# The low one-hots of a count in two halves, and four scatter groups moved to an earlier stage

## The chip, the core and the metric

The kernel runs on one core of a Trainium2 chip. The metric is device time in microseconds: the median over runs of the whole program. TensorE (PE), VectorE (DVE), ScalarE (ACT), GpSimd (POOL) and SyncE (SP) run side by side and wait for each other through semaphores.

## What is computed

One layer of a graph network on 6250 nodes with 256 features and 206250 edges of the first list (100000 pairs in both directions and a loop per node), and 131072 edges of a second list for a router. Cut to what matters here:

```python
xn = layernorm(x)
neigh_mean = segment_sum(xn[src], dst) / max(degree, 1)        # per node
gnn = normalize(relu(concat([xn, neigh_mean]) @ W + b))
x = x + gnn + linear_attention(xn)                             # folded into one matrix
# router: graph attention over the second edge list, on layernorm(x)
e = leaky_relu(a_src[src] + a_dst[dst])
alpha = exp(e - segment_max(e, dst)) / segment_sum(...)
scores = layernorm(segment_sum(h[src] * alpha, dst))
out = x + sum over the best 2 of 4 experts of gate * mlp(layernorm(x))
```

## The kernel before

Nodes are 49 blocks of 128. The program is a row of stages, each a block of one instruction list per engine, with a barrier behind it. Three stages matter.

The main stage (lines 1016 to 1261) does two jobs at once. The first is the neighbour sum. The first edge list is sorted by destination; for a pair of blocks (25 pairs) the sources of each of 128 nodes and 64 slots are split into a high part (the source's block) and a low part (its row). DVE turns both into one-hots (`onehots`, through the helper on line 62): per set, one low one-hot of 16 x 128 columns and two high ones of 16 x 50 on 64 partitions each. A pair has eight sets, and two buffers `u`. PE multiplies low by high, eight small matmuls per group (`build`, 16 groups per pair, two groups per set), which counts how often a row of `x` is a neighbour. ACT copies the counts (`counts`, line 1173), and one pair later PE multiplies them with `x_parts` (`multiply`, line 1222). ACT and DVE put the sums together (`highs`, `sums`, lines 1182 and 1125) and SP stores them.

The second job sorts the router's edges by destination: 128 groups of 8 columns of 128 edges. Five groups ride along with each pair. For each, SP spreads the destinations over the partitions (line 1078), DVE builds one-hots (`place`, lines 1135 to 1141), PE counts and looks up (`prefix`, `lookup`), and DVE writes the place of each edge (`rank`, lines 1145 to 1149). DVE's order within a pair is written out: sets 1 and 2, a place group, sets 3 and 4, a place group, set 5, a place group, sets 6 and 7, a place group, set 8, a place group. POOL then scatters the edges' sources to their places, one indirect DMA per column, eight per group (`scatter`, line 1013), in order of the groups as the semaphore `po` tells that a group's places are there. POOL does so for the first `EARLY` = 96 groups. At its end DVE copies the sources and places of the columns that are left into a tile that lives on (lines 1163 and 1164).

The node stage follows (lines 1277 to 1473), after one edge pass that a flag skips. POOL scatters the `LATE` = 1024 - 96 x 8 = 256 columns that are left (line 1310). The other engines compute the node update, and at the end SP stores the router's table (line 1328). Two more skipped edge passes follow, then the last stage, in which POOL gathers table rows by the sorted sources, so that it needs all scatters and the table.

The semaphore `oh` counts finished one-hots, three per set. PE waits before an even group for all three of its set. The odd group uses the second half of the same set's columns and has no wait for `oh` of its own.

Of the kernel before, what the change touches and what calls it, by code (L numbers as in the profile page):

```python
# [27 lines left out]
P = 128  # L28
# [4 lines left out]
def hold(eng, sem, value):  # L33

    eng.wait_ge(sem, value)
    if not isinstance(value, int):
        eng.nop(nofuse=True)

def after(b, k):  # L40

    return not isinstance(b, int) or b >= k
# [15 lines left out]
def one_hot(nc, out, ids, iota):  # L58

    p, n, w = out.shape
    return nc.vector.tensor_tensor(out.rearrange("p n (w t) -> p n w t", t=2), ids.unsqueeze(2).to_broadcast([p, n, w // 2, 2]),  # L62
                                   iota.rearrange("p (w t) -> p w t", t=2).unsqueeze(1).to_broadcast([p, n, w // 2, 2]), ALU.is_equal)
# [26 lines left out]
def build(nc, x, src, dst, gnn_w, gnn_b, w_qkv, w_out, b_out, w_gat, att_src, att_dst, b_gat,  # L90
# [59 lines left out]
    def sem(name):  # L150
        live.append(nc.alloc_semaphore(name=name))
        return live[-1]
# [14 lines left out]
    with top:  # L167
# [14 lines left out]

        UP, DOWN = 1024.0, 2048.0

        EARLY, J = 96, 8
        LATE = RT - EARLY * J
        ag = sb(top, "attention", [P, NB, PAY])
        held = ag[:, :, :].rearrange("p b c -> p (b c)").bitcast(I32)
# [19 lines left out]
        with ExitStack() as st:  # L208
# [57 lines left out]
            s = {k: sem(f"search_{k}") for k in ("keys", "iota", "off", "fine", "ch", "rs", "rs_out", "end")}  # L266
# [567 lines left out]
        lot = sb(gst, "src_low", [P, NPAIR, P, 2], BF16)  # L834
# [4 lines left out]
        with ExitStack() as st:  # L839
# [12 lines left out]
            s = {k: sem(f"slots_{k}") for k in names}  # L852
# [163 lines left out]
        G = 8  # L1016
        ROUNDS = P // G
        with ExitStack() as st:
            at = sb(st, "counts", [P, 2, P, 2 * HB], F16)
            ohl = sb(st, "low_onehot", [P, 2, 2 * G, P], BF16)  # L1020
            ohh = sb(st, "high_onehot", [P, 2, 2 * G, 2 * HB], BF16)
            iol = sb(st, "low_ids", [P, P], BF16)
# [19 lines left out]
            s = {k: sem(f"sum_{k}f") for k in names}  # L1042
# [56 lines left out]
            def _(dve):  # L1099
# [8 lines left out]
                def onehots(g):  # L1108
                    def body(m, q, h):
                        u = g % 2  # L1110
                        if after(m, 1) or g >= 2:
                            hold(dve, s["cnt_ps"], m * ROUNDS + 2 * (g - 1))
                        ids = lambda t, a, b: t[a:b, bass.ds(m, 1), g * 2 * G:(g + 1) * 2 * G, :].rearrange("p a b c -> p (a b) c")
                        one_hot(nc, ohl[:, u, :, :], ids(lot, 0, P), iol[:, :]).then_inc(s["oh"], 1)
                        for j in range(2):
                            a, b = j * SLOT, (j + 1) * SLOT
                            one_hot(nc, ohh[a:b, u, :, j * HB:(j + 1) * HB], ids(hit, a, b), iol[a:b, 0:HB]).then_inc(s["oh"], 1)
                    return body

                def sums(m, q, h):  # L1120
# [78 lines left out]
            @block.tensor  # L1199
            def _(pe):  # L1200
                def build(g):
                    def body(m, q, h):
                        if g % 2 == 0:
                            hold(pe, s["oh"], (m * (ROUNDS // 2) + (g // 2)) * 3 + 3)
                        if after(m, 1) or g >= 2:
                            hold(pe, s["cnt_ok"], m * ROUNDS + (g - 1))
                        for i in range(G):
                            c, u = (g % 2) * G + i, (g // 2) % 2
                            w = i % (G // 2) * 2 * HB
                            mm = nc.tensor.matmul(pb[:, g % 2, i // (G // 2), w:w + 2 * HB], ohl[:, u, c, :], ohh[:, u, c, :], start=True, stop=True)  # L1210
                        mm.then_inc(s["cnt_ps"], 1)
                    return body

                def multiply(g):
                    def body(m, q, h):
                        if g == 0:
                            hold(pe, s["cnt_ok"], m * ROUNDS + ROUNDS)
                        for n in range(2 * NB * g // ROUNDS, 2 * NB * (g + 1) // ROUNDS):
                            j, k = n // NB, n % NB
                            if k == 0 and after(m, 1):  # L1220
                                hold(pe, s["ns"], m * 2 + (j - 1))
                            mm = nc.tensor.matmul(pm[:, j, :], at[:, q, :, j * HB + k], xhl[:, k, :], start=k == 0, stop=k == NB - 1)  # L1222
                            if k == NB - 1:
                                mm.then_inc(s["sum_ps"], 1)
                    return body

                def prefix(g, q, m):
                    if after(g, 1):  # L1230
                        hold(pe, r["cp"], g)
                    hold(pe, r["oh2"], g * 5 + 2)
                    nc.tensor.matmul(pc[:, 0:(J + 1) * NB].rearrange("p (a b) -> p a b", b=NB), ident4[:, :],
                                     cp[:, 1 - q, J * NB:(J + 1) * NB].unsqueeze(1).to_broadcast([P, J + 1, NB]), start=True, stop=True, skip_group_check=True)
                    for j in range(J):
                        mm = nc.tensor.matmul(pc[:, (j + 1) * NB:(J + 1) * NB].rearrange("p (a b) -> p a b", b=NB), dlo[:, q, j, :],  # L1236
                                              dhi[:, q, j:j + 1, 0:NB].to_broadcast([P, J - j, NB]), start=False, stop=True, skip_group_check=True)
                    mm.then_inc(r["pc"], 1)

                def lookup(g, q, m):
                    hold(pe, r["cp"], g + 1)
                    hold(pe, r["oh2"], g * 5 + 5)
                    if after(g, 1):
                        hold(pe, r["tz"], g)
                    for j in range(J):
                        at_j = pz[:, j * NB:(j + 1) * NB]
                        nc.tensor.matmul(at_j, dlt[:, q, j * P:(j + 1) * P], base[:, :], start=True, stop=False)
                        nc.tensor.matmul(at_j, dlt[:, q, j * P:(j + 1) * P], cp[:, q, j * NB:(j + 1) * NB], start=False, stop=False)
                        mm = nc.tensor.matmul(at_j, same[:, q, j, :], dhi[:, q, j, 0:NB], start=False, stop=True)  # L1250
                    mm.then_inc(r["pz"], 1)

                stages = []
                for g in range(ROUNDS):
                    stages += [(0, build(g)), (1, multiply(g))]
                    if g % 3 == 1 and g < ROUNDS - 1:
                        stages.append((0, group_steps([(1, lookup)], g // 3)))
                    if g % 3 == 0 and g > 0:
                        stages.append((0, group_steps([(0, prefix)], g // 3 - 1)))
                steps(pe, stages, NPAIR)  # L1260
                group_rest([(1, lookup), (0, prefix)])
# [15 lines left out]
        with ExitStack() as st:  # L1277
# [24 lines left out]
            s = {k: sem(f"node_{k}") for k in names}  # L1302
# [526 lines left out]
```

## Time and profile before

| | us |
|---|---|
| median of 3 runs | 3139.54 (3134.06 to 3142.44) |
| profiled execution | 3134.58 |
| its span | 3132.5 |
| busy: PE, DVE, ACT, POOL | 2265.6, 1953.2, 927.4, 2085.0 |
| main stage, on DVE | 527 to 1667 |
| node stage, on DVE and POOL | 1670 to 2009 |
| last stage | from 2019 |

Times in the rows are microseconds from the start of the span, mean durations nanoseconds. A group of instructions shows its count, its busy time, the mean of one, and the idle time of the engine ahead of them with what ended it; "issue" there means that the engine waited for nothing that the profile shows. In a timeline each row has its start, its length, the engine, the line, the tiles, how many instructions were merged, and in brackets the idle time ahead of it.

### The profile page before, as it was taken

The page shows a single profiled execution, that of the slowest core. Times are in us where ns is not written, and L with a number is a line of the kernel's source. Part 1 is how long each engine was busy: PE and PEld are TensorE (multiplying, and loading weights), DVE is VectorE, ACT ScalarE, POOL GpSimd, SP SyncE. Part 2 cuts the span into 40 slices and gives each one's busy share as a digit, 9 for nine tenths or more (in the row PEclk, how much of TensorE's full clock was granted, in tenths as well). Part 3 has the DMA queues.
Part 4 walks back from the last instruction along what each step waited for, and adds up shares of the span by engine and source line. Part 5 has one row for each costly group of instructions (what it writes and reads, how often), then busy time and mean ns, then how long its engine had stood idle before and what let it go on. Part 6 is the DMA issues. An engine that isn't in the chain of part 4 may idle for free. (4 is left out here: it accounts for less than half of the span.)

```text
span 3132.5 us, 52136 instructions
## 1 busy us (share of the span) xinstructions
PE 2265.6 (72%) x16304; PEld 1720.5 (55%) x16304; DVE 1953.2 (62%) x4256; ACT 927.4 (30%) x1591; POOL 2085.0 (67%) x2078
## 2 busy tenths in 40 slices
PE   2878853888888888888884977077766677666764
PEld 1444442556655565556563867066655566555653
DVE  7787787988888888888863347023344433443345
ACT  1433302333333333333320122032233222322232
POOL 0124361777777777777776777677777777777773
PEclk7999955899999999999996995588888888888887
DMA  6512321111111111111115220311222222222221
GB/s 200 177 34 77 54 40 17 39 39 28 41 37 37 31 37 39 36 37 31 41 26 132 81 54 3 62 31 35 44 39 40 39 40 40 42 41 39 40 39 44
DMA packets 192729, 155.22 MB, mean 50 GB/s; under 512 B 95283, under 2 KB 166964, under 8 KB 192455
## 3 DMA queue, kind: packets, MB, share of 16 engines
q1 hardware_dynamic: 116135, 102.10, 12.9%
q0 software_dynamic: 67264, 43.20, 8.1%
q10 hardware_dynamic: 9216, 8.58, 0.9%
q8 instruction: 50, 0.82, 0.1%
q14 instruction: 64, 0.52, 0.1%
HBM read 121.73 MB, written 40.04 MB: 52 GB/s over the span
## 5 line engine op out<-in xcount | busy, mean ns | idle before, releaser
L1013 POOL DMA_INDIRECT router_src_sorted<-edge_src,edge_place x768 | 859.2, 1119 | 268.0 <-issue 247.3
L1624 POOL DMA_INDIRECT gather_rows<-router_table,gather_index x784 | 768.2, 980 | 240.0 <-issue 238.8
L1222 PE MATMUL ps_sums<-x_parts,counts 128*128 128x512 f16 x2450 | 632.0, 398 | 1.7 <-DVE sums L1125 1.7
L1655 PE MATMUL ps_hidden<-x1n_cols,w_sb 128*128 128x256 f32 (+1 forms) x1600 | 399.3, 414 | 306.5 <-ACT hidden L1691 300.4
L1655 PEld LDWEIGHTS ps_hidden<-x1n_cols,w_sb 128*128 128x128 f32 x1600 | 333.9, 214 | 368.1 <-ACT hidden L1691 309.4
L1173 ACT CAST counts<-ps_counts 128x800 f16<-128x800 f32 x400 | 329.6, 825 | 506.5 <-PE ps_counts L1210 504.4
L1222 PEld LDWEIGHTS ps_sums<-x_parts,counts 128*128 128x128 f16 x2450 | 313.9, 142 | 153.2 <-issue 31.7
L1742 DVE TENSOR_TENSOR slot_scores<-node_rows,slot_mask 128x328 f32<-128x328 f32 (+1 forms) x25 | 12.6, 503 | 586.8 <-DMA node_rows<-router_rows_sorted,router_starts 586.8
L1670 PE MATMUL ps_expert_out<-w_sb,hidden 128*128 128x256 f32 x1568 | 357.1, 381 | 0.0
L1210 PE MATMUL ps_counts<-high_onehot,low_onehot 128*128 128x100 bf16 x3200 | 225.4, 217 | 180.8 <-DVE high_onehot L62 177.7
L1670 PEld LDWEIGHTS ps_expert_out<-w_sb,hidden 128*128 128x128 f32 x1568 | 299.5, 191 | 50.9
L1013 POOL DMA_INDIRECT router_src_sorted<-attention x256 | 255.6, 998 | 99.0 <-issue 83.1
L1210 PEld LDWEIGHTS ps_counts<-high_onehot,low_onehot 128*128 128x128 bf16 x3200 | 182.9, 103 | 225.8 <-issue 170.1
L62 DVE TENSOR_TENSOR low_onehot<-src_low,low_ids 128x2048 bf16<-128x2048 bf16 x200 | 249.5, 1248 | 12.7 <-issue 2.5
L62 DVE TENSOR_TENSOR high_onehot<-src_high,low_ids 64x800 bf16<-64x800 bf16 x400 | 226.5, 566 | 6.3
L1691 ACT ACTIVATE hidden<-ps_hidden,b_cols 128x256 f32<-128x256 f32 (+1 forms) x400 | 158.6, 475 | 117.8 <-PE ps_hidden L1655 117.5
L639 PE MATMUL ps_kv<-wkv_cols,work 128*128 128x512 f32 x392 | 185.8, 619 | 0.0
L1699 ACT ACTIVATE node_rows<-slot_scores 128x328 f32<-128x328 f32 (+1 forms) x25 | 11.8, 471 | 487.3 <-DVE slot_scores L1747 487.3
L1189 ACT ACTIVATE places<-ps_places 128x441 f16<-128x441 f32 x128 | 69.2, 541 | 209.3 <-PE ps_places L1236 209.3
L362 POOL COPY x_parts<-x_parts_stage 128x512 f16<-128x512 f16 x49 | 30.2, 617 | 150.8 <-ACT x_parts_stage L579 150.8
L1236 PE MATMUL ps_places<-dst_high_onehot_s,dst_low_onehot_s 128*128 128x392 f16 (+7 forms) x1024 | 126.4, 266 | 0.0
L1236 PEld LDWEIGHTS ps_places<-dst_high_onehot_s,dst_low_onehot_s 128*128 128x128 f16 x1024 | 97.1, 100 | 51.5 <-issue 2.8
(302 smaller groups left out, 3647.8 us busy)
## 6 DMA issues: line engine op xcount, KB each, us to landing
dst_low_spread<-router_dst_low SPq DMA_DIRECT2D x128, 256.0 KB
gather_rows<-router_table,gather_index POOLq DMA_INDIRECT x784, 2.4
router_src_sorted<-edge_src,edge_place POOLq DMA_INDIRECT x768
router_rows_sorted<-gather_rows SPq DMA_DIRECT2D x49, 160.0 KB, 1.7
neighbour_sum<-sums SPq DMA_DIRECT2D x50, 128.0 KB, 2.8
xn_table<-x_rows SPq DMA_DIRECT2D x7, 896.0 KB
x_rows<-x_padded ACTq DMA_DIRECT2D x7, 896.0 KB, 13.5
neigh_rows<-neighbour_sum SPq DMA_DIRECT2D x49, 128.0 KB
```

The lines of the kernel that those rows point to most:

```text
L62: return nc.vector.tensor_tensor(out.rearrange("p n (w t) -> p n w t", t=2), ids.unsqueeze(2).to_broadcast([p, n, w // 2, 2]), iota.rearra ...
L639: mm = nc.tensor.matmul(pkv[:, q, half * INNER:(half + 1) * INNER], xc_[:, q, k * P:(k + 1) * P], wkv[:, k, half * INNER:(half + 1) * INNE ...
L1013: nc.gpsimd.indirect_dma_start(SL, bass.IndirectOffsetOnAxis(ap=at_, axis=0), what, None, bounds_check=CHUNKS * ROWS - 1, oob_is_err=False ...
L1173: nc.scalar.copy(at[:, q, g * G:(g + 1) * G, :].rearrange("p (k a) b -> p k (a b)", k=2), pb[:, g % 2, :, 0:G * HB]).then_inc(s["cnt_ok"], 1)
L1189: nc.scalar.activation(cp[:, q, :], pc[:, 0:(J + 1) * NB], ACT.Copy, scale=PLACE).then_inc(r["cp"], 1)
L1210: mm = nc.tensor.matmul(pb[:, g % 2, i // (G // 2), w:w + 2 * HB], ohl[:, u, c, :], ohh[:, u, c, :], start=True, stop=True)
L1222: mm = nc.tensor.matmul(pm[:, j, :], at[:, q, :, j * HB + k], xhl[:, k, :], start=k == 0, stop=k == NB - 1)
L1236: mm = nc.tensor.matmul(pc[:, (j + 1) * NB:(J + 1) * NB].rearrange("p (a b) -> p a b", b=NB), dlo[:, q, j, :], dhi[:, q, j:j + 1, 0:NB].to ...
L1624: nc.gpsimd.indirect_dma_start(row_buf[:, q, j, :], None, TAB, bass.IndirectOffsetOnAxis(ap=ix[:, c, j:j + 1], axis=0)).then_inc(got[q], 16)
L1655: mm = nc.tensor.matmul(phid[:, g % 4, (t % 2) * W * P:(t % 2) * W * P + n], w1s[:, k, t // FT, (t % FT) * P:(t % FT + 1) * P], XT[:, k, m ...
L1670: mm = nc.tensor.matmul(y_, hid[:, m % 2, e * FT + t, i * P:(i + 1) * P], w2s[:, e * FT + t, :], start=False, stop=t == FT - 1, skip_group ...
L1691: nc.scalar.activation(hid[:, m % 2, t, 0:n], phid[:, t // 2 % 4, (t % 2) * W * P:(t % 2) * W * P + n], ACT.Gelu, bias=b1c[:, t:t + 1]).th ...
```

## The change

Each set's low one-hot becomes two instructions of 8 x 128 columns. The first half stays ahead of the high ones, the second comes behind them. `oh` counts four per set; PE waits before an even group for the first three, and before an odd group for all four. `EARLY` is 100 instead of 96, so POOL scatters 800 columns in the main stage and 224 in the node stage.

```diff
-        EARLY, J = 96, 8
+        EARLY, J = 100, 8
@@ onehots
-                        one_hot(nc, ohl[:, u, :, :], ids(lot, 0, P), iol[:, :]).then_inc(s["oh"], 1)
+                        one_hot(nc, ohl[:, u, 0:G, :], ids(lot, 0, P)[:, 0:G, :], iol[:, :]).then_inc(s["oh"], 1)
                         for j in range(2):
                             a, b = j * SLOT, (j + 1) * SLOT
                             one_hot(nc, ohh[a:b, u, :, j * HB:(j + 1) * HB], ids(hit, a, b), iol[a:b, 0:HB]).then_inc(s["oh"], 1)
+                        one_hot(nc, ohl[:, u, G:2 * G, :], ids(lot, 0, P)[:, G:2 * G, :], iol[:, :]).then_inc(s["oh"], 1)
@@ build
-                        if g % 2 == 0:
-                            hold(pe, s["oh"], (m * (ROUNDS // 2) + (g // 2)) * 3 + 3)
+                        hold(pe, s["oh"], (m * (ROUNDS // 2) + (g // 2)) * 4 + 3 + g % 2)
```

## Rows read from the trace of the kernel before

**Rows 1.** The page: span and instructions.
```profile
span 3132.5 us, 52136 instructions
```
**Rows 2.** Groups of POOL's instructions in the main stage: the scatters.
```profile
L1013 POOL DMA_INDIRECT router_src_sorted<-edge_src,edge_place x768 | 859.2, 1119 | 268.0 <-issue 247.3 <-DVE edge_place L1149 20.8
```
**Rows 3.** POOL's timeline: main stage's first scatter, a long pause, last scatter, node stage's first.
```profile
544.82 1.32 POOL L1013 DMA_INDIRECT router_src_sorted<-edge_src,edge_place  x1 [17.40 <-DVE edge_place L1149]
...
872.30 0.97 POOL L1013 DMA_INDIRECT router_src_sorted<-edge_src,edge_place  x1 [2.97 <-issue]
...
1653.39 1.24 POOL L1013 DMA_INDIRECT router_src_sorted<-edge_src,edge_place  x1 [0.30 <-issue]
1670.58 0.97 POOL L1013 DMA_INDIRECT router_src_sorted<-attention  x1 [15.94 <-POOLq L158]
```
**Rows 4.** POOL's timeline late in the main stage: three scatters.
```profile
1592.02 1.79 POOL L1013 DMA_INDIRECT router_src_sorted<-edge_src,edge_place  x1 [0.30 <-issue]
1594.11 0.97 POOL L1013 DMA_INDIRECT router_src_sorted<-edge_src,edge_place  x1 [0.30 <-issue]
1595.39 1.31 POOL L1013 DMA_INDIRECT router_src_sorted<-edge_src,edge_place  x1 [0.30 <-issue]
```
**Rows 5.** DVE's timeline in the same stretch.
```profile
1591.74 1.23 DVE L62 TENSOR_TENSOR low_onehot<-src_low,low_ids 128x2048 bf16<-128x2048 bf16 x1
1592.88 1.16 DVE L62 TENSOR_TENSOR high_onehot<-src_high,low_ids 64x800 bf16<-64x800 bf16 x2
1594.08 1.30 DVE L62 TENSOR_TENSOR low_onehot<-src_low,low_ids 128x2048 bf16<-128x2048 bf16 x1
1595.30 1.16 DVE L62 TENSOR_TENSOR high_onehot<-src_high,low_ids 64x800 bf16<-64x800 bf16 x2
1596.49 0.69 DVE L62 TENSOR_TENSOR dst_low_onehot_s<-edge_dst_low,low_ids 128x1024 f16<-128x1024 bf16 x1
1597.10 0.36 DVE L62 TENSOR_TENSOR dst_high_onehot_s<-edge_dst_high,low_ids 128x400 f16<-128x400 bf16 x1
```
**Rows 6.** DVE's timeline between the main and the node stage.
```profile
1666.44 0.28 DVE L1164 COPY attention<-edge_place 128x256 int32<-128x256 int32 x1
1670.01 0.48 DVE L1409 MEMSET bias_rows_f<- 65x512 f32 x1 [3.29 <-PEq L158]
```
**Rows 7.** SP's timeline at the end of the node stage.
```profile
1955.62 0.38 SPq L1328 DMA_DIRECT2D router_table<-router_rows  x1
```
**Rows 8.** The landing of that store, from the view of line 1328.
```profile
DMA to landing us min/median/max: 11.6/11.6/11.6
```
**Rows 9.** POOL's timeline: the 224th and the last late scatter, and the last stage's first instruction.
```profile
1964.69 0.97 POOL L1013 DMA_INDIRECT router_src_sorted<-attention  x1 [0.30 <-issue]
...
2008.27 0.97 POOL L1013 DMA_INDIRECT router_src_sorted<-attention  x1 [0.30 <-issue]
2018.84 0.17 POOL L1605 IOTA edge_slot_ids<- 128x41 f32 x1 [9.60 <-POOLq L158]
```
**Rows 10.** PE's timeline at the sixth set of one pair and the first of the next.
```profile
1077.55 0.52 PE L1210 MATMUL ps_counts<-high_onehot,low_onehot 128*128 128x100 bf16 x8 [2.07 <-DVE high_onehot L62]
...
1095.98 0.83 PE L1210 MATMUL ps_counts<-high_onehot,low_onehot 128*128 128x100 bf16 x8 [4.79 <-DVE high_onehot L62]
```
**Rows 11.** Waits in 605 to 1600 us, some 23 pairs: total, times, longest.
```profile
PE ps_counts L1210 <- DVE high_onehot L62: 149.7, 47, 4.9
DVE dst_low_onehot_s L62 <- DMA dst_low_spread<-router_dst_low: 24.2, 23, 2.0
DVE looked_up L1145 <- PE ps_lookup L1250: 7.3, 9, 1.8
DVE looked_up L1145 <- issue: 3.1, 7, 0.5
```
**Rows 12.** DVE's timeline: the sums of two pairs, eleven pairs apart.
```profile
1092.33 0.76 DVE L1125 SCALAR_TENSOR_TENSOR sums<-ps_sums,sum_high 128x256 f32<-128x256 f32 x2 [2.00 <-ACT sum_high L1182]
...
1580.42 0.76 DVE L1125 SCALAR_TENSOR_TENSOR sums<-ps_sums,sum_high 128x256 f32<-128x256 f32 x2 [2.07 <-ACT sum_high L1182]
```

## The prediction

> **What bounds the kernel now.** I read the list of costliest groups first, then POOL's timeline at both ends of the two stages that scatter, then the waits and timelines of DVE and PE inside the main stage. The profiled execution took 3134.58 us for a span of 3132.5 [rows 1]; the three timed runs have a median of 3139.54, so this execution is 5 us below it.
>
> POOL is what to watch. In the main stage it issues 768 scatters (line 1013) and never waits for their input but at the start: its idle time is "issue", about 0.3 us per scatter [rows 2]. An undisturbed scatter takes 0.974 us and the next starts 0.305 later, a step of 1.279. Six times, every 113 scatters, the pause is 2.97 instead of 0.30 [rows 3]. From 544.82 that makes 768 x 1.279 + 6 x 2.67 = 998.3 us, and the busy time of the group holds 859.2 - 768 x 0.974 = 111.2 us more [rows 2]. The sum, 1654.0, is where the last scatter really ends: 1653.39 + 1.24 = 1654.6 [rows 3]. So POOL runs the stage at its own pace, and 111 us of it is delay.
>
> The delay is VectorE's doing, and rows 4 and 5 side by side show how. A scatter asks at 1592.02, 0.28 us into a low one-hot; it takes 1.79, so it is let go at 1592.84, 0.13 before that op ends at 1592.97. One asks at 1595.39, 0.09 into a high one-hot, and takes 1.31. One asks at 1594.11, 0.03 after a low one-hot began: it takes 0.97, and the DVE op pays 0.07 (1.30 for 1.23). So an op holds every scatter that asks between 0.05 after its start and 0.12 before its end.
>
> DVE ends the main stage: its last copy ends at 1666.72, 12 us after POOL, and the next stage starts at 1670 [rows 6, 3]. In the node stage it is the other way round. SP issues the table store at 1955.62 and it lands 11.6 us later, at 1967.2 [rows 7, 8], after which only POOL works: its 256 late scatters end at 2009.24 and the last stage begins at 2018.84 [rows 9].
>
> **The change, part by part.** *Four groups move.* The node stage has 224 scatters instead of 256. The 224th started at 1964.69 and would end at 1965.66, so POOL is done 43.6 us sooner (32 x 1.279 and one long pause, which falls after the 226th). What is late next is the table store at 1967.2; POOL's way from its last scatter to the stage's end is some 4 us, an estimate: 9.6 us from 2009.24 to 2018.84 [rows 9] with two skipped edge passes, against 3.3 with one where DVE came last [rows 6], a pass put at 2.3. That gives 1969.7, still behind the store. So the node stage gives 43.6; at worst, if the store slips by several us, 40. The copies on lines 1163 and 1164 shrink by an eighth, nothing.
>
> The main stage gets the 32 scatters and a seventh pause: 43.6 us of POOL. There are 12 us of room behind DVE. If nothing else changed, POOL would end at 1698, 4 us more would follow, and the stage would end 35 us later: net 8 us gained. All else hangs on the split.
>
> *The split, on POOL.* A pair of blocks takes 44.4 us: the sums of eleven pairs lie 488.1 apart [rows 12]. In it DVE runs 8 low one-hots (1.225 us), 16 high ones (0.57), and for the places 15 ops of 1024 columns (0.69) and 5 of 0.36 [rows 5]. If scatters asked at even odds over time, an op of length L would add w x w / 2 with w = L - 0.17: 8 x 0.556 + 16 x 0.078 + 15 x 0.135 + 5 x 0.02 = 7.82, over 44.4 us 0.176 us per scatter, 135 in all. Measured are 111, so 0.82 of it, and the low ones are 4.45 of 7.82, 57% or 64 us. A half has 1024 columns, as the low one-hot of the places has: 0.69 long [rows 5]. Sixteen of them give 16 x 0.135 = 2.16, the total 5.53, and 0.82 x 5.53 / 43.9 = 0.103 us per scatter; over the 755 scatters that fall into the loop 78 us. Yet scatters fall in step with DVE: let go at the end of a first half, a scatter asks again 1.28 us later, and two high ones take 0.59 + 0.60, so it asks about 0.04 after the second half began and passes. If that always held, the low ones would cost nothing and 47 would be left; unchanged it is 111. I take 68, nearer to the even odds, because the step is broken wherever a place group stands between. POOL then ends at 544.8 + 800 x 1.279 + 7 x 2.67 + 68 = 1654.7, with bounds of 1634 and 1698, and the stage 4 us later: 1659.
>
> *The split, on DVE and PE.* A low one-hot starts its successor 1.14 us after itself, one of 1024 columns 0.61 [rows 5]: each split costs 0.08 us, 200 splits 16 us of DVE if nothing covers them. What PE waits for comes 0.61 instead of 1.14 into a set, 0.53 sooner. In a pair PE waits for DVE twice, 4.79 us at the first set and 2.07 at the sixth [rows 10], 47 waits in 23 pairs [rows 11], and is busy back to back from the sixth set to the pair's end, where DVE waits 2.0 us for ScalarE's part of the sums [rows 12]. So a pair is DVE from the sums to the last set, then PE. Along that path: sets one and two cost 0.16, which go into the wait for the spread destinations (24.2 / 23 = 1.05 us per pair, ended by a DMA that starts from the sums); the lookup that DVE waits 0.45 for (10.4 / 23) is ready 0.53 sooner, of which I count 0.38, since the DMA is late in some pairs; sets three to seven cost 0.40; the last set's first part is ready 0.53 sooner. Sum -0.51 us per pair, 24 pairs, -12 us: DVE's last copy at 1655. Bounds: -16 with the whole 0.53, +15 if no wait takes any of it.
>
> The Trainium skill (VectorE: DVE Perf Modes, the section on the fixed extra latency per instruction) speaks against splitting: small tiles pay the fixed cost each, measured there as about 150 cycles at 0.96 GHz, 0.156 us. By that, an estimate, the splits cost 31 us, the path -0.13 per pair, and DVE would end at 1663; rows 5 show half of that price, and I stay with the rows.
>
> *The added waits.* PE now also waits before odd groups (line 1204): behind it are 8 count matmuls, then ScalarE's copy and the sums. The second half ends 0.6 us after the high ones, while PE has the even group's eight matmuls (0.52) and six of the sums in between [rows 10]. Nothing, and up to 0.3 us at the first set if that cover were gone.
>
> *Sum.* The main stage ends at the later of POOL (1659) and DVE (1655) instead of 1666.7: -7.7. The node stage: -43.6. Nothing behind is touched. 3134.6 - 51.3 = 3083.3; for a median, which stood 5 us higher, 3086.
>
> **The rivals.** *POOL late.* The split shortens little, delays stay between 85 and 111 us. For it: the even odds give 78 already, and 0.02 us in an op's length decides whether a scatter falling in step passes or is held. Against: 57% of the delay belongs to the ops that are halved. POOL ends at 1672 to 1698, the result is 3100 to 3131.
>
> *Slower: in step the wrong way.* Each first or second half catches a scatter near its start and holds it up to 0.69 - 0.17 = 0.52 us; 400 halves could cost 208 us. It decides from 130 us of delay in all, where the main stage grows by more than the node stage gives; at 150 the result is 3170. Against: even odds give half of that, and the old order had the same chance to lock and stayed at 0.82 of even.
>
> *DVE held by scatters.* A scatter that is let in would keep DVE from its next op until it ends, 0.97 us. The split adds 8 gaps per pair, and 31 scatters in 44.4 us find one of the 0.52 us windows before such a gap 0.36 times, so 2.9 more scatters per pair would each cost DVE up to 0.97: 2.8 us per pair, 67 in all. DVE would end at 1722 and the result be 3150. Against it: behind the scatter that began at 1594.11 DVE lost 0.07, and went on inside it [rows 4, 5]. The Trainium skill (SBUF — State Buffer, the section on two separate sides) has such a rule: of a GpSimd op and a DVE op with two SBUF inputs, whichever starts first gets the shared ports for the whole instruction. For the scatter that asks second the trace agrees, to within 0.13 us; for the DVE op that asks second it does not.
>
> *The split brings PE nothing* (it waits elsewhere): DVE +15, the main stage ends at 1682, 3106 to 3111.
>
> **How the numbers follow.** Forecast (delay 47 to 85, 3074 to 3100): 0.64. POOL late: 0.25, of it 0.05 within 0.3% of before. In step the wrong way: 0.04, of it 0.01 within. DVE held: 0.01. Nothing for PE: 0.04. The node stage giving less than 40: 0.02. A run of this kernel can be told from no change at about 0.3%, 9 us. Faster 0.64 + 0.20 + 0.04 + 0.02 = 0.90, same 0.06, slower 0.04. The range takes in the low bound of the delay with DVE at -16 (3074) and POOL late up to about 100 us of delay (3118).
>
> **What would show it.** In the profile after: POOL's 800 scatters with a mean near 0.974 + 68 / 800 = 1.06 us instead of 1.119; their last one ending near 1655 and DVE's last copy at about the same time; PE's waits for DVE near 4.3 and 1.5 us; pairs of 43.9 us; the node stage's last scatter some 295 us after its first. Wrong would be a mean scatter above 1.1, a pair longer than 44.4, or a node stage that ends with SP.

## The result, and the profile after

The kernel became faster, by less than half of what was forecast: 3116.64 us median (3107.49 to 3123.21) against 3139.54 before, a ratio of 0.9929 with an interval of 0.9912 to 0.9946. The forecast was 3086, 53 us less; 23 us came. The profiled execution took 3113.97 us, 20.6 less than the one before; the prediction's sum was 51.3. That the median still lies between 3074 and 3118, the ends of what the prediction takes in, is luck: it got there by costs that are in none of its cases.

The page: the span, two of the DMA queues (packets, megabytes, share of 16 engines), and the group of the main stage's scatters.

```profile
span 3112.3 us, 52887 instructions
...
q8 instruction: 86, 1.41, 0.2%
q14 instruction: 115, 0.94, 0.1%
...
L1013 POOL DMA_INDIRECT router_src_sorted<-edge_src,edge_place x800 | 858.9, 1074 | 279.5 <-issue 259.9
```

POOL did what was forecast: a mean scatter of 1074 ns where 1060 was expected and 1119 stood before [rows 2]. The delay is 858.9 - 800 x 0.974 = 79.7 us instead of 111; the prediction took 68 and had 78 by even odds.
POOL's timeline, at the lines of [rows 3, 9]: first and last scatter of the main stage, first and last of the node stage, start of the last stage.

```profile
542.59 1.27 POOL L1013 DMA_INDIRECT router_src_sorted<-edge_src,edge_place  x1 [17.11 <-DVE edge_place L1150]
...
1662.87 0.97 POOL L1013 DMA_INDIRECT router_src_sorted<-edge_src,edge_place  x1 [0.31 <-issue]
1684.68 0.97 POOL L1013 DMA_INDIRECT router_src_sorted<-attention  x1 [20.84 <-POOLq L158]
...
1979.27 0.97 POOL L1013 DMA_INDIRECT router_src_sorted<-attention  x1 [0.30 <-issue]
1998.01 0.17 POOL L1605 IOTA edge_slot_ids<- 128x41 f32 x1 [17.77 <-POOLq L158]
```

VectorE's timeline: the sums of two pairs that follow each other with the instruction behind each, and its last copy of the main stage.

```profile
1092.58 0.75 DVE L1126 SCALAR_TENSOR_TENSOR sums<-ps_sums,sum_high 128x256 f32<-128x256 f32 x2 [1.30 <-ACT sum_high L1183]
1096.47 0.69 DVE L62 TENSOR_TENSOR low_onehot<-src_low,low_ids 128x1024 bf16<-128x1024 bf16 x1 [3.13 <-issue]
...
1140.21 0.76 DVE L1126 SCALAR_TENSOR_TENSOR sums<-ps_sums,sum_high 128x256 f32<-128x256 f32 x2 [1.41 <-ACT sum_high L1183]
1140.88 0.68 DVE L62 TENSOR_TENSOR low_onehot<-src_low,low_ids 128x1024 bf16<-128x1024 bf16 x1
...
1680.85 0.27 DVE L1165 COPY attention<-edge_place 128x224 int32<-128x224 int32 x1
```

POOL waits 20.84 us between the stages: VectorE's last copy ends at 1681.12, 14.4 us later than before [rows 6], although the stage began some 2 us sooner. Behind the sums of every second pair VectorE stands still for 3.13 us, with "issue" as the reason: it waits for nothing that the profile knows. The loop (`steps`) holds two pairs, so this is the back-edge, the place where VectorE branches from the loop's end to its start.

The waits of [rows 11], in the same stretch (total, times, longest).

```profile
PE ps_counts L1210 <- DVE high_onehot L62: 163.9, 47, 7.1
...
DVE low_onehot L62 <- issue: 28.9, 10, 3.1
...
DVE looked_up L1146 <- PE ps_lookup L1250: 13.0, 14, 1.7
...
DVE dst_low_onehot_s L62 <- DMA dst_low_spread<-router_dst_low: 10.1, 12, 1.5
```

The ten waits, 2.9 us in the mean, are the back-edges. TensorE, which was to wait 4.3 and 1.5 us in a pair for VectorE, waits up to 7.1 at a time. Pairs take 45.4 us in the mean, and a pair longer than 44.4 is one of the prediction's own signs of being wrong.

Where the 20.2 us of the span come from: the main stage's first scatter starts 2.2 sooner; from there to VectorE's last copy 1138.5 us instead of 1121.9, +16.6; from the copy to the node stage -0.3; the node stage from its first scatter to the last stage 313.3 instead of 348.3, -34.9; the last stage +0.6. Two terms missed: +16.6 where -7.7 stood, and -34.9 where -43.6 stood.

The instructions of the stage ends, at POOL: the DRAIN with which it leaves the main stage (line 1018) and the node stage (line 1277), nanoseconds min/median/max and when. Before:

```profile
L1018 POOLq DRAIN  x1: 7395/7395/7395, 1656.0 to 1656.0; - x1
```
```profile
L1277 POOLq DRAIN  x1: 2513/2513/2513, 2010.6 to 2010.6; - x1
```

After:

```profile
L1018 POOLq DRAIN  x1: 785/785/785, 1667.8 to 1667.8; - x1
```
```profile
L1277 SPq COMPARE_BRANCH  x1: 38/38/38, 1981.8 to 1981.8; - x1
...
L1277 POOLq COMPARE_BRANCH  x1: 38/38/38, 1982.9 to 1982.9; - x1
L1277 POOLq DRAIN  x1: 9123/9123/9123, 1983.0 to 1983.0; - x1
```

The scatters of the node stage did end when they were to, 295.6 us after the first. Behind them POOL waits until all have landed, branches, and drains. The DRAIN takes 9.12 us instead of 2.51, and it begins 2.8 us after the last scatter ends instead of 1.4. These 8.0 us are most of the 8.7 that the node stage gave less. The four DRAINs go by the scatters since the last long pause, which comes after every 113: 90 of them 7.39, 30 of them 2.51, 9 of them 0.79, 111 of them 9.12, some 0.082 us each. The change moved the count of the node stage from 30 to 111. The later start goes with the table store: SP has it landed at 1981.8, after the last scatter ended (1980.24), and POOL branches 1.1 us behind that. In three runs below in which the store lands later still against the scatters (f100, e2, e4), POOL branches 5.8 to 6.0 us after its last scatter, and each time 0.9 behind SP; in f101, which stores only behind the scatters, 1.2 again. So where the store has not landed when the scatters end, POOL's wait ends with it; how the one holds the other is not shown.

### The profile page after: what moved, and what is told of

Same layout as the page of the kernel before. It is cut to its first block and busy times, and to the rows that moved or that the text cites. A ratio compares the mean times of both kernels' runs of the same rounds, so it can differ in the third digit from the quotient of the medians.

```text
span 3112.3 us, 52887 instructions
## 1 busy us (share of the span) xinstructions
PE 2274.4 (73%) x16304; PEld 1723.6 (55%) x16304; DVE 1973.5 (63%) x4456; ACT 925.5 (30%) x1591; POOL 2054.1 (66%) x2078
## 5 line engine op out<-in xcount | busy, mean ns | idle before, releaser
L1013 POOL DMA_INDIRECT router_src_sorted<-edge_src,edge_place x800 | 858.9, 1074 | 279.5 <-issue 259.9
L62 DVE TENSOR_TENSOR low_onehot<-src_low,low_ids 128x1024 bf16<-128x1024 bf16 x400 | 273.8, 700 | 43.4 <-issue 28.9
L1013 POOL DMA_INDIRECT router_src_sorted<-attention x224 | 224.9, 1004 | 91.5 <-issue 70.7
```

The lines of the kernel that those rows point to most:

```text
L1013: nc.gpsimd.indirect_dma_start(SL, bass.IndirectOffsetOnAxis(ap=at_, axis=0), what, None, bounds_check=CHUNKS * ROWS - 1, oob_is_err=False ...
```

## The experiments

**Theories.** *Place of the loop.* VectorE's list comes in packets of 8192 bytes, 128 instructions of 64 bytes. In the trace of the changed kernel they come about 1.0 us after VectorE passes instruction 1248, 1376 and 1504 of its list, at the same three places in every pass, and after each branch back; so the list is cut there into pieces of 128. The positions are counted in the program's list; a pass has 343 recorded instructions before and 375 after. The old loop lies at 1139 to 1481, in three such pieces; the new one, which also has 24 more instructions ahead of it, at 1163 to 1537, in four. By this theory a loop in four pieces is fetched anew in each pass, and VectorE stands still at the back-edge until its start is there again. *The halves' own price*: they cost more than the 0.08 us counted. *The added waits* of TensorE, whose list is fetched more often too.

Waits that are already satisfied, put ahead of the loop, move it without changing it. The edit, here with 32, stands behind the wait for `iota` in runs e1, e2 and e3; in the others that have it, ahead of that wait, where VectorE idles (there one wait that stood in the list goes, and the text counts the instructions that the list gains). Each ratio is against the kernel before as measured in the same round, with a median of 3137 to 3144 us.

```diff
                 dve.wait_ge(s["hz"], 2)
+                for _ in range(32):
+                    dve.wait_ge(s["hz"], 2)
+                    dve.nop(nofuse=True)
```

**Run e1: the old kernel with 32 waits.** 

> The kernel before, with 32 waits that are already satisfied put ahead of VectorE's first pair, where it idles some 6 us for POOL's iota; nothing in the loop is changed. Theory 1 (place of the loop): in the trace of the changed kernel the packets of the instruction queue of 8192 bytes, 128 instructions, come where VectorE crosses instruction 1248, 1376 and 1504 of its list; the loop before lies at 1139 to 1481, in three such pieces, after it lies at 1163 to 1537, in four, and is then fetched again at every back-edge. The 32 waits move the old loop to 1171 to 1513, so it touches the fourth piece. Expected: a stall of about 3.1 us after the sums of every second pair, ten of them, 28 us in all, VectorE's last copy near 1694, the median near 3165 (3155 to 3172), and some 50 more 8192-byte instruction packets. Theory 2 (the halves cost VectorE and TensorE more than was counted): no change, 3139. Theory 3 (TensorE's added waits): no change, 3139.

Measured 3181.14, a ratio of 1.0129 (1.0103 to 1.0154). VectorE's timeline shows the stall in a kernel without halves:

```profile
1111.10 0.76 DVE L1128 SCALAR_TENSOR_TENSOR sums<-ps_sums,sum_high 128x256 f32<-128x256 f32 x2 [2.35 <-ACT sum_high L1185]
1114.96 1.23 DVE L62 TENSOR_TENSOR low_onehot<-src_low,low_ids 128x2048 bf16<-128x2048 bf16 x1 [3.10 <-issue]
```

The page has 115 packets on that queue, as the changed kernel has. The old kernel has neither halves nor added waits, so the first theory holds; the cost, 41 us, is above the expected 25.

**Run g1: the old kernel with 112 waits.** 

> The kernel before with 112 satisfied waits ahead of its loop instead of 32. The loop then lies at 1251 to 1593, again in three pieces of 128 (1248 to 1631). If the place of the loop is what counts: no stall, pairs of 44.4, and only what the waits themselves take, 112 x 0.07 us less the 6 us in which VectorE idles, some 2 us: 3138 to 3146, against 3181 with 32 waits. If more waits ahead of the loop were what cost the time: above 3181.

Measured 3143.02, 1.0011 (0.9990 to 1.0031): more waits, and no stall. It is the place, not the waits.

**Run e2: the changed kernel with 89 waits behind the wait for iota.** 

> The changed kernel, with 89 waits that are already satisfied in the same place, which moves its loop of 375 instructions to 1252 to 1626, into three pieces of 128. Theory 1: no stall after the sums, pairs near 44.1 us throughout, VectorE's last copy some 28 us sooner, near 1653, so that POOL ends the main stage at about 1666 to 1672; the median 3100 to 3108. Theory 2: the stall stays or comes back elsewhere, pairs stay at 45.5, 3116. Theory 3: TensorE's list is untouched and so are its refetches; what they cost stays, 3116.

Measured 3105.21, 0.9883 (0.9859 to 0.9908). No stall, pairs of 44.4. The 89 waits cost 6.5 us in that place, and VectorE still ends the main stage.

**Run f100: the same, ahead of the wait for iota.** 

> The changed kernel with 88 satisfied waits as before, now ahead of VectorE's wait for POOL's iota, where they cost nothing (in the earlier run they stood behind it, and the first scatter came 6.5 us later after the iota). The loop lies at 1251 to 1625, in three pieces of 128. Place of the loop: no stall after the sums, VectorE's last copy 1140 us after the iota instead of 1156, the median 16 us below the changed kernel, 3098 to 3103. If the halves were what cost the time: 3116.

Measured 3102.46, 0.9863 (0.9842 to 0.9883). The waits from 605 to 1600 us:

```profile
PE ps_counts L1213 <- DVE high_onehot L62: 136.8, 45, 4.4
...
DVE dst_low_onehot_s L62 <- DMA dst_low_spread<-router_dst_low: 21.2, 22, 1.7
...
DVE looked_up L1149 <- PE ps_lookup L1253: 10.2, 18, 1.4
...
DVE low_onehot L62 <- issue: 2.4, 11, 0.3
```

The 28.9 us of the back-edges are down to 2.4. The main stage is 18.3 us shorter than in the changed kernel in the profiles, and the two ratios to the kernel before (0.9863 and 0.9929) are 21 us apart.

**Run g2: the changed kernel with 59 waits.** 

> The changed kernel with 59 satisfied waits instead of 88. Its loop lies at 1222 to 1596 and touches four pieces. If the place counts: the stall of 2.8 to 3.2 us stays at each of the ten back-edges, pairs near 45.4, the median 3112 to 3122, as without waits. If the waits helped in another way (a later start of VectorE, another phase against the scatters): near 3102, as with 88.

Measured 3121.89, 0.9936 (0.9916 to 0.9955): the stall is back (28.8 us in ten waits).

**Run h1: the changed kernel with 109 waits.** 

> The changed kernel with 109 satisfied waits instead of 88: the loop lies at 1272 to 1646. In pieces of 128 instructions with edges at 1248, 1376, 1504 and 1632 it touches four. In pieces of 256 with edges at 1248, 1504 and 1760 it touches two, as the kernels with 88 and 112 waits do, and all the kernels that stalled touch three. If three pieces of 128 (and the next) are what is held: the stall of 2.8 to 3.2 us at each back-edge, pairs of 45.4, about 3121. If two pieces of 256 are: no stall, pairs of 44.4, about 3104.

Measured 3128.68, 0.9982 (0.9967 to 0.9998), 8 us above what was expected with the stall, and in the waits:

```profile
DVE low_onehot L62 <- issue: 28.8, 10, 3.1
```

Pieces of 128, then. The eight kernels that bear on the place, side by side; "main stage" is from POOL's first scatter to VectorE's last copy in the profiled execution:

| kernel | loop at | pieces of 128 | stall | main stage, us | median, us |
|---|---|---|---|---|---|
| before | 1139 to 1481 | 3 | no | 1121.9 | 3139.54 |
| g1, old loop | 1251 to 1593 | 3 | no | 1124.5 | 3143.02 |
| e1, old loop | 1171 to 1513 | 4 | yes | 1165.8 | 3181.14 |
| after | 1163 to 1537 | 4 | yes | 1138.5 | 3116.64 |
| g2, new loop | 1222 to 1596 | 4 | yes | 1143.9 | 3121.89 |
| h1, new loop | 1272 to 1646 | 4 | yes | 1153.7 | 3128.68 |
| e2, new loop | 1252 to 1626 | 3 | no | 1122.9 | 3105.21 |
| f100, new loop | 1251 to 1625 | 3 | no | 1120.2 | 3102.46 |

In all four kernels with four pieces the stall is there at each back-edge, in the other four at none. What it costs differs, 18 us (after against f100) to 41 (e1 against g1), though the ten stalls take 29 to 32 in each. The pairs go with TensorE's granted clock, which in a stalled pair is at the lower level, 1.2 GHz, when TensorE begins after its wait. In the changed kernel four of the stalled pairs have 2.4 GHz granted again 8.6 to 8.8 us after the sums and take 45.9 to 46.0 us; six have it at 10.4 to 12.0 and take 46.8 to 47.6. In e1 it is 10.4 to 11.6 in all ten, and they take 47.3 to 48.0. In h1 five have it early, but the clock falls a second time, 32.4 to 32.7 us after the sums; all ten take 47.4 to 47.9. Why the clock rises early in one pair and late in another is not settled, and no run changed it alone behind a stall.

The Trainium skill (Runtime: NRT & Kernel Launch, the section on the mechanics of instruction fetch) says that most engines hold 512 instructions of their list, and that a taken branch to a place outside what is held waits for a fetch. The stalls agree, if the piece behind the loop is held as well, which is argued and not shown: three pieces of a loop and the next one are 512. It also puts the block at 256 instructions; by that h1, which touches two such blocks as e2, f100 and g1 do, would not stall, and it does. With the blocks' edges shifted by 128, e1 would touch two and not stall, and it does too. The measurement decides: count pieces of 128 for VectorE.

**Run e4: 100 groups alone, no halves.** 

> 100 groups alone, no split. POOL then bounds the main stage: its last scatter near 1698, the stage some 35 us longer; the node stage gives 35 (as it did in the changed kernel) rather than 43.6. All theories: 3131 to 3142. It tells what the split is worth for POOL: the mean scatter stays near 1.119 us where the changed kernel has 1.074.

Measured 3130.82, 0.9965 (0.9949 to 0.9981).

```profile
L1013 POOL DMA_INDIRECT router_src_sorted<-edge_src,edge_place x800 | 888.2, 1110 | 281.6 <-issue 258.7
```

POOL needs 1150.3 us from its first scatter's start to its last one's end, and 1108.3 in f100 with halves: the split is worth 42 us to POOL.

**Run e3: the split alone, 96 groups, 89 waits.** 

> The split alone, with 96 groups as before, and the same 89 waits. POOL then ends the main stage some 30 us ahead of VectorE, so the main stage is VectorE and TensorE alone. The prediction's own term was -12 us for VectorE's last copy (-16 to +15), with the fetch out of the way. Theory 1: 3120 to 3132, pairs of 43.9 to 44.2. Theory 2: at or above 3139, pairs of 44.4 or more. Theory 3: as theory 2.

Measured 3138.50, 0.9990 (0.9974 to 1.0006). The pairs take 44.38 us, as before. Some 6 us of the time are the waits. So the halves are no loss to VectorE and TensorE, and little gain: the profiled main stage takes 1122.2 us against 1124.9 in e4, and the medians with the waits taken off allow 8. Were the place of the loop all that the prediction missed here, the whole -12 of the forecast would show; it does not, so the gain of the halves was put too high as well.

**Run f101: as f100, with 101 groups.** 

> The same with 101 groups, 808 scatters in the main stage and 216 in the node stage. POOL ends the main stage at about 1134 us after the iota, still ahead of VectorE. In the node stage the scatters end some 12 us ahead of the landing of the table store, and POOL's DRAIN at the end, which so far took 0.082 us for each scatter since the last long pause (90 scatters 7.39, 9 scatters 0.79, 30 scatters 2.51, 111 scatters 9.12), takes 103 x 0.082 = 8.4 us and ends ahead of the store; in the main stage 17 x 0.082 = 1.4 us. So the node stage is bound by SP: some 303 to 306 us from its first scatter to the next stage instead of 313 to 316, the median 8 to 11 us below the kernel with 100 groups, 3088 to 3094. If the DRAIN did not go by the scatters but by something else, the node stage stays at 313 and the time with it.

Measured 3090.24, 0.9828 (0.9807 to 0.9848). The end of the node stage:

```profile
L1280 POOLq DRAIN  x1: 8470/8470/8470, 1966.6 to 1966.6; - x1
L1280 SPq COMPARE_BRANCH  x1: 38/38/38, 1979.7 to 1979.7; - x1
```

The DRAIN takes the 8.4 us worked out for it (in the main stage 1.44, as worked out too) and ends at 1975.1, ahead of SP, whose store lands at 1979.7. The node stage takes 304.5 us and is SP's now. In the main stage POOL is done 1140.5 us after the iota's start and VectorE 1139.5: the two are level, so POOL would end the stage later with one more group.

**Run f101_even_wait: TensorE waits for all four before an even group.** 

> The same, but TensorE waits before an even group for all four one-hots and before an odd group for none, so that the second half, which stands last, holds the first group. Every set is then ready 0.6 us later for TensorE. What the early half is worth: at the first two sets nothing (the spread destinations and the lookup come no sooner), at the last set 0.6 us per pair, 14 us in all: 3102 to 3106. If the early half is worth nothing anywhere: as with 101 groups, within 4 us. TensorE's loop is then as long as before the change, and its list is not fetched again in the loop; if that fetch cost anything, this run gets it back.

```diff
-                        hold(pe, s["oh"], (m * (ROUNDS // 2) + (g // 2)) * 4 + 3 + g % 2)
+                        if g % 2 == 0:
+                            hold(pe, s["oh"], (m * (ROUNDS // 2) + (g // 2)) * 4 + 4)
```

Measured 3126.38, 0.9937 (0.9914 to 0.9959). Pairs of 45.6 instead of 44.4, twice the loss that was expected, so with halves it is worth 1.3 us per pair that TensorE may start on the first one.

**Runs f101_warm, g3, g4: what holds a pair.** The 12 matmuls, ahead of a pair's first wait for one-hots (cut; the wait for `cnt_ok` that stood behind that one moves ahead of them):

```diff
+                        if g == 0 and after(m, 1):
+                            hold(pe, s["cnt_ok"], m * ROUNDS + (g - 1))
+                            for n in range(12):
+                                nc.tensor.matmul(pb[:, 0, 0, :], xhl[:, 0, 0:P], xhl[:, n, :], start=True, stop=True)
```

> The kernel with 101 groups, and 12 matmuls of 512 columns, whose result is overwritten, on TensorE where it waits for a pair's first set (some 4 us), so that it does not pause there. In the kernels with halves TensorE starts a pair 0.54 us sooner, but works at the lower clock until 8.3 us after the sums instead of 7.6, and the lookup comes no sooner. If the clock is what took the gain: the granted clock of the main stage rises from 0.91 to 0.95 or more, the lookup comes some 1 us sooner, pairs of 43.5 to 44.0 instead of 44.4, VectorE's last copy 10 to 20 us sooner; POOL then ends the main stage, and the median falls by 4 to 6 us only. If the pair is held by something else (the spread destinations that land 7 us after the sums): pairs stay at 44.4 and the time as with 101 groups.

Measured 3088.93, 0.9843 (0.9820 to 0.9866). The start of a pair, first with 101 groups, then with the 12 matmuls (sums, the first two groups of counts, the first lookup):

```profile
1101.15 0.76 DVE L1129 SCALAR_TENSOR_TENSOR sums<-ps_sums,sum_high 128x256 f32<-128x256 f32 x2 [1.31 <-ACT sum_high L1186]
...
1104.27 0.83 PE L1213 MATMUL ps_counts<-high_onehot,low_onehot 128*128 128x100 bf16 x8 [4.26 <-DVE high_onehot L62]
...
1104.89 2.76 PE L1225 MATMUL ps_sums<-x_parts,counts 128*128 128x512 f16 x6
...
1107.45 0.87 PE L1213 MATMUL ps_counts<-high_onehot,low_onehot 128*128 128x100 bf16 x8
...
1108.12 2.28 PE L1225 MATMUL ps_sums<-x_parts,counts 128*128 128x512 f16 x6
...
1110.24 0.19 PE L1251 MATMUL ps_lookup<-place_base,dst_low_onehot_cols 128*128 128x49 f16 x1
```
```profile
1090.47 0.76 DVE L1129 SCALAR_TENSOR_TENSOR sums<-ps_sums,sum_high 128x256 f32<-128x256 f32 x2 [1.46 <-ACT sum_high L1186]
...
1093.35 0.52 PE L1217 MATMUL ps_counts<-high_onehot,low_onehot 128*128 128x100 bf16 x8
...
1093.87 1.48 PE L1229 MATMUL ps_sums<-x_parts,counts 128*128 128x512 f16 x6
...
1095.19 0.52 PE L1217 MATMUL ps_counts<-high_onehot,low_onehot 128*128 128x100 bf16 x8
...
1095.55 1.47 PE L1229 MATMUL ps_sums<-x_parts,counts 128*128 128x512 f16 x6
...
1096.86 0.19 PE L1255 MATMUL ps_lookup<-place_base,dst_low_onehot_cols 128*128 128x49 f16 x1
```

After its pause of 4.26 us TensorE works at the lower of its levels (1.2 GHz): 0.83 for eight small matmuls instead of 0.52. Kept busy it works at 2.4 GHz here, and the lookup starts 6.4 us after the sums instead of 9.1. The windows from 605 to 1600 us, again with 101 groups and then with the matmuls (length, busy time of PE and instructions, granted clock, DMA share, GB/s):

```profile
605.00:1600.00 995.00, 858.31 (x8804) 0.92 0.17 37
```
```profile
605.00:1600.00 995.00, 890.91 (x9034) 0.97 0.17 38
```

Yet the pairs stay at 44.4: the clock alone is not what holds them. The wait that is left at the first place group is this one; for the lookup VectorE waits no more:

```profile
DVE dst_low_onehot_s L62 <- DMA dst_low_spread<-router_dst_low: 27.4, 21, 2.3
```

The 12 matmuls also make TensorE's own loop longer: its branch back takes 3.4 to 3.8 us in every pass of this run, with 140 packets on its queue. So SP's list was changed, with the first two spreads ahead of the store of the sums:

```diff
-                steps(sp, [*((0, group_steps([(0, spread)], i)) for i in range(PG)), (1, store)], NPAIR)
+                steps(sp, [*((0, group_steps([(0, spread)], i)) for i in range(2)), (2, store),
+                           *((0, group_steps([(0, spread)], i)) for i in range(2, PG))], NPAIR)
```

> The kernel with 101 groups and the loop in three pieces; in SP's list a pair's first two spreads stand ahead of the store of the sums instead of behind it, so that they land before the sums and VectorE no longer waits for them (some 1 us per pair). Two gates: if a pair is held at its first place group by the spread and by the lookup, which come at nearly the same time (VectorE could take the lookup 9.4 us after the sums, TensorE delivers it at 9.8), taking one away moves the wait to the other: the wait for the spread goes, the wait for the lookup grows from 0.3 to 2 us per pair, pairs stay at 44.2 to 44.4, and the time within 5 us of 3090. If the spread alone holds the pair: pairs of 43.3, VectorE 24 us sooner; POOL then ends the main stage, so the time changes little, and the pairs are to be read.

> The same, with the 12 matmuls that keep TensorE busy while it waits for a pair's first set, so that the lookup comes 3 us sooner. Two gates: with both taken away neither wait is left, and the pair shrinks by the 1 to 2 us that VectorE waited: 42.4 to 43.4; VectorE's last copy 20 to 45 us sooner, and POOL ends the main stage, so that the median falls by less than 6 us. If something else holds the pair (ScalarE's part of the sums, TensorE's own work): 44.2 or more.

Measured 3098.98 (0.9865, 0.9822 to 0.9908) and 3096.70 (0.9845, 0.9795 to 0.9894), 6 to 9 us above f101, where 5 either way or a few us less were expected; the intervals overlap, and the profiled main stage of g3 is no longer than that of f101 (1119.6 and 1120.6 us). The waits for the lookup, without and with the 12 matmuls; in both the wait for the spread destinations is gone:

```profile
DVE looked_up L1150 <- PE ps_lookup L1254: 32.9, 22, 1.7
```
```profile
DVE looked_up L1150 <- PE ps_lookup L1258: 4.7, 4, 1.4
```

Means over 18 pairs of the loop, us after the sums, worked out from VectorE's timeline (the pairs of g4 vary, from 42.5 to 45.8):

| kernel | first set's high ones end | spread destinations taken | lookup taken | last set's high ones end | next sums |
|---|---|---|---|---|---|
| e4, no halves | 3.14 | 6.97 | 9.67 | 38.18 | 44.40 |
| f101 | 2.59 | 6.89 | 9.83 | 38.15 | 44.37 |
| f101_warm | 2.60 | 7.16 | 9.69 | 38.00 | 44.37 |
| g3 | 2.59 | 5.71 | 9.82 | 38.16 | 44.38 |
| g4 | 2.60 | 5.72 | 8.43 | 36.75 | 43.36 |

Two gates stand one behind the other at the first place group: the spread at about 7, the lookup at 9.8. Take either away and the other holds (f101_warm, g3); take both away and the pair is 1.0 us shorter, VectorE's last copy 18 us sooner than in g3 (1656.8 against 1675.2). The time stays, since POOL then ends the main stage: its last scatter ends at 1675.2.

**TensorE's list.** The third theory has no run of its own, but the traces bear on it. Where TensorE's list is fetched again, its branch back takes 4.5 to 5.0 us; the longest of the changed kernel, 4945 ns, is in this line:

```profile
L81 PEldq COMPARE_BRANCH  x92: 76/215/4945, 107.7 to 1868.5; - x92
```

This comes in four passes of the changed kernel, one of f100 and two of f101, and in none before; each goes with nine more packets on q8 (86, 59 and 68 against 50). The branch begins while matmuls still run and ends ahead of the next pair's first one-hots, inside the 4 us that TensorE waits for them. The two pairs of f101 behind such a branch take 44.5 and 44.6 us, as the others in that place do (44.4 to 44.6). So no cost of it is seen there.

## Why the prediction was right and where it was wrong

**POOL's delay: right.** 79.7 us for 68, within the bounds of 47 to 111. Without the stalls 66.8 (f100) and 60.5 (e2), with whole one-hots 109.0 (e4). How much of it is falling in step and how much even odds no run separates. The rival "POOL late" did not come, though the result lies in its 3100 to 3131, and scatters did not fall in step the wrong way. A scatter that is let in costs the VectorE op behind it 0.07 us (0.76 for 0.69), so VectorE was not held either. For the VectorE op that asks second, the rule of the Trainium skill (SBUF — State Buffer, two separate sides) does not show here either: it would cost up to 0.97.

**"Each split costs 0.08 us, 200 splits 16 us": right for the instruction, and not all of it.** Between back-to-back sets the step grew from 2.40 to 2.48 us. That VectorE's loop grew from 343 to 375 instructions was not counted at all. It moved into a fourth piece of its list, and ten back-edges cost 18 us (after against f100). This is the failed step: the longer loop was put at nothing without a reason. No rival named it; the bound of +15 was drawn from the ops alone. The queue of instruction packets on the page and the number of instructions in a pass were there to be read.

**"-0.51 us per pair, 24 pairs, -12 us": the mechanism of the waits right, the gain wrong.** TensorE's wait at the first set fell as forecast (4.26 in f101 for 4.3); the one at the sixth stayed at 2.00 (e2), where 1.5 was expected. Of the -0.51, -0.13 stood for sets three to eight, and 28.51 became 28.32, -0.19. The other -0.38 was the lookup, said to be ready 0.53 sooner: it came 0.16 later (9.67 to 9.83). TensorE began the pair 0.54 us sooner, but had 2.4 GHz again only 8.5 us after the sums (f101) instead of 7.6 (e4), and the spread destinations allowed little more anyway. So some 2 to 8 us of the 12 came (e3, and 1120.2 for 1121.9 in f100), in the first pairs of the stage; behind them a pair is as long as before (44.37 both times).

**"The node stage gives 43.6": the scatters right, the stage 8.7 too high.** POOL's way from its last scatter to the stage's end was taken as the same 4 us for any count, worked out from one row; it holds a DRAIN that depends on the count of scatters, 2.51 before and 9.12 after, and a wait for the landing that the table store can hold, 1.4 us more here.

**The rivals.** "The split brings PE nothing" described the waits and gains nearly as they were, but its +15 was not from there: with the loop in place VectorE loses nothing. That its main stage ends at 1682 and VectorE's last copy came at 1681.1 is luck. Of the prediction's sums, 544.82 + 998.3 + 111.2 is 1654.3 and not 1654.0, and the ends 3074 and 3100 are those of a profiled execution; as medians, like 3086, they would be some 5 us higher. Nothing above hangs on either. Put together: the main stage was to give 7.7 us and took 16.6: the stalls cost 18.3 (1138.5 against 1120.2 in f100), and the halves without them gave 1.7; the node stage gave 34.9 for 43.6. With the 1.9 us by which the stages around them differ, 24.3 + 8.7 - 1.9 = 31.1 us, the distance from 51.3 to 20.2.

## What to carry to other kernels

An edit that adds instructions to a loop, however cheap each is, has a second price: where the loop lies in the engine's list. Count the instructions of a pass and look at the instruction queue's packets in a stretch of the loop; if they rise with the change and a wait for "issue" stands at the branch back, move the loop (a few satisfied waits in an idle place ahead of it are enough) before judging the edit. And a gain at the start of a chain counts only if no other gate, a DMA issued at a fixed point or an engine at its lower clock, stands right behind it.

The changed kernel with its loop in three pieces and one more group in the main stage (f101) beats both: 3090 us, 1.7% below the kernel before in the same round.

## What the runs showed of the hardware

- VectorE's list comes in pieces of 128 instructions. A loop that lies in three of them stays; one that touches four is fetched anew in each pass, and VectorE then stands still for 2.7 to 3.4 us at the branch back instead of 0.2 to 0.3. From 1000 to 1500 us, some five and a half passes, the instruction queue moves 6 packets before, 33 after and 6 in f100.
- POOL's DRAIN at a stage's end takes 0.082 us per scatter since its last long pause (0.79 to 9.12 us seen), so that, where POOL ends the stage, the number of scatters modulo 113 is worth up to 9 us.
- A store of 490 KB that has not landed when POOL's last scatter ends goes with a longer wait of POOL for its landing: up to 6.0 us after that end (e4, f100), 0.9 to 1.3 behind SP; without it 1.2.
- TensorE's list was fetched again in parts too (86 packets for 50): branches back of 4.5 to 5.0 us, inside its wait for the first one-hots, with no cost that the pairs show.
